# One-hot tile of the second layer's fetch: VectorE's compare replaced by ScalarE's square and relu

**Trace summary.** How to read it: one execution, slowest core, us unless ns; L and a number is a source line. 1 busy time by engine, 2 the same in 40 slices (tenths; PEclk the granted TensorE clock), 3 DMA queues, 4 the chain that set the end, 5 groups by cost and what they waited for, 6 DMA issues and landing times. The chain is left out here.

```text
span 3580.6 us, 94162 instructions
## 1 busy us (share of the span) xinstructions
PE 2316.8 (65%) x31556; PEld 1777.7 (50%) x31556; DVE 2614.4 (73%) x4979; ACT 1270.2 (35%) x3255; POOL 2150.0 (60%) x2075
## 2 busy tenths in 40 slices
PE   2687888888806888888888298883233333288644
PEld 1577777777703444444444298882122222177532
DVE  2499999999837999999998398993344444389632
ACT  0366666666603444444444022221222222011011
POOL 0188888888816777777777288881677777211100
PEclk9999999999957787777877599995555555599855
DMA  3344444444441111111112654552211111344400
GB/s 50 91 66 69 64 66 69 62 68 69 61 66 35 25 27 26 25 29 25 25 28 22 68 87 74 81 83 25 31 23 24 23 23 24 72 84 83 103 0 5
DMA packets 388292, 177.26 MB, mean 50 GB/s; under 512 B 306451, under 2 KB 342259, under 8 KB 388214
## 3 DMA queue, kind: packets, MB, share of 16 engines
q0 software_dynamic: 127376, 49.28, 16.6%
q1 hardware_dynamic: 260870, 127.47, 15.9%
HBM read 135.34 MB, written 41.24 MB: 49 GB/s over the span
## 5 line engine op out<-in xcount | busy, mean ns | idle before, releaser
L739 POOL DMA_INDIRECT l_src<-w_rows_s,w_to x416 | 699.4, 1681 | 161.7 <-issue 119.1
L753 DVE TENSOR_SCALAR w_oh<-w_row_s,node_id 128x1024 bf16<-128x1024 f16 x1325 | 565.5, 493 | 12.2 <-DMA w_emb<-in_embU 11.8
L1676 PE MATMUL w_pg<-w_wa,w_featT 64*128 64x384 f32 x1680 | 480.5, 677 | 121.5 <-DVE w_prod L1543 118.7
L886 PE MATMUL w_p_g<-h2p,w_oh 128*128 128x96 bf16 x10600 | 490.3, 207 | 104.9 <-DVE w_oh L753 104.9
L2611 POOL DMA_INDIRECT n_xg<-t_x,n_idx x432 | 407.7, 944 | 224.1 <-issue 125.8
L886 PEld LDWEIGHTS w_p_g<-h2p,w_oh 128*128 128x128 bf16 x10600 | 465.8, 99 | 137.2 <-DVE w_oh L753 120.4
L1429 POOL DMA_INDIRECT w_xg<-t_x,w_idx x432 | 417.3, 966 | 163.6 <-issue 153.8
L1543 DVE TENSOR_TENSOR w_prod<-w_pg,hid 128x768 f32<-128x768 f32 x416 | 394.6, 948 | 25.1 <-PE w_pg L1676 25.1
L1971 POOL DMA_INDIRECT l_src<-w_rows,w_to x156 | 343.2, 2200 | 85.3 <-issue 42.5
L1552 DVE TENSOR_REDUCE w_out<-w_prod 128x48 f32<-128x768 f32 x416 | 383.5, 942 | 0.0
L1676 PEld LDWEIGHTS w_pg<-w_wa,w_featT 64*128 64x128 f32 x1680 | 171.1, 238 | 294.7 <-DVE w_prod L1543 251.4
(11 more groups left out here) (322 smaller groups left out, 4164.5 us busy)
## 6 DMA issues: line engine op xcount, KB each, us to landing
w_row_s<-src_row SPq DMA_DIRECT2D x108, 256.0 KB
w_row_d<-dst_rel SPq DMA_DIRECT2D x108, 256.0 KB
w_row<-dst_rel SPq DMA_DIRECT2D x108, 256.0 KB
w_feat<-in_edge_feat SPq DMA_DIRECT2D x54, 128.0 KB
w_xg<-t_x,w_idx POOLq DMA_INDIRECT x432, 2.4
n_xg<-t_x,n_idx POOLq DMA_INDIRECT x432
l_dst<-w_rows POOLq DMA_DIRECT2D x52, 132.0 KB, 3.4
l_src<-w_rows_s,w_to POOLq DMA_INDIRECT x416
```

The costliest lines, as they stand in the source:

```text
L739: pool.indirect_dma_start(out=t.l0_src[n][:], out_offset=bass.IndirectOffsetOnAxis(ap=to[b][:, u:u + 1], axis=0), in_=rows_s[b][:, u, :], ...
L753: ins_ = dve.tensor_scalar(oh[c][:, j, :], row_s[b][:], t.node_id[:, c * BC + j:c * BC + j + 1], None, ALU.is_equal)
L886: mm = pe.matmul(p_g[b][:, u, :], oh[c][:, j, u * P:(u + 1) * P], t.h2p[:, c * BC + j].rearrange("p a d -> p (a d)"), start=False, stop=False)
L1676: pe.matmul(p_g[u % 2][:, h, 0:HALF], x[r:r + 64], wa[r:r + 64].rearrange("k m w c -> k (m w c)"), start=True, stop=True).then_inc(g_done, 1)
```

**Starting point.**

| what | value |
|---|---|
| median of three runs | 3583.92 us (3579.2 to 3585.41) |
| profiled execution | 3582.23 us, its span 3580.6 us |
| loop of the second layer, stretch read | 1110 to 1960 us, 850 us |
| VectorE busy in it | 824.38 us |
| TensorE busy in it, granted clock | 710.23 us, 0.78 |
| GpSimd busy in it | 615.08 us |
| ScalarE busy in it | 398.74 us |

**Task.**

```python
def _forward(x, edge_src, edge_dst, edge_vec, emb, norm, W1, W2):
    xs = jnp.concatenate([x[edge_src, :8], x[edge_dst, :8]], axis=1)
    xv = jnp.concatenate([x[edge_src, 8:].reshape(E, 8, 3), x[edge_dst, 8:].reshape(E, 8, 3)], axis=1)
    y1, y2 = _sph(edge_vec)
    h = 2.0 ** 0.5 * jax.nn.relu(emb @ W1 / 10.0 ** 0.5)
    w = (h @ W2 / 16.0 ** 0.5).reshape(E, 7, MUL, MOUT)
    ...
    edge_ftr = jnp.concatenate([s_act, (gates[:, :, None] * v_out).reshape(E, 24)], axis=1) * norm[:, None]
    return jax.ops.segment_sum(edge_ftr, edge_dst, num_segments=N)
```

**Patch.** VectorE's `match_at`, one compare over 128x1024, is taken out. ScalarE makes the same tile in two activations: the square of (row - lane) into a new 32-bit tile `apart`, and relu(1 - that) into `at`. ScalarE makes the tiles of the first two groups before its loop, and in the loop that of group g+2 in every second quad, between the tanh and the `components` of that quad.

```diff
     @block.vector
     def _(dve):
+        dve.tensor_scalar(lane_neg[:], t.lane[:], -1.0, None, ALU.mult).then_inc(lane_done, 1)
...
-        def match_at(g, b, turn):
-
-            dve.wait_ge(loaded[b], turn * (16 * LOADS))
-            dve.tensor_scalar(at[b][:].rearrange("p u e -> p (u e)"), row[b][:], t.lane[:, 0:1], None,
-                              ALU.is_equal).then_inc(at_done, 1)
...
-        match_at(0, 0, 1)
         dots(0, 0, 0, 16 * QUAD, 1, first_step)
...
                 multiply(0)
-                if half == 0:
-                    dve.wait_ge(fetched, g * 2 + 2)
-                    match_at(g + 1, 1 - b, i + (b + 1))
                 dots((q + 1) % 4, q + 1, i * 2 + (q + 1) // 2, (i + (2 if q == 3 else 1)) * (16 * QUAD),
...
-        dve.wait_ge(fetched, NG * 2 + 2)
-        match_at(NG + 1, 1, NITER + 1)
...
     @block.scalar
+        def match_at(g, b, turn):
+
+            act.wait_ge(loaded[b], turn * (16 * LOADS))
+            act.activation(apart[:], row[b][:], ACT.Square, bias=lane_neg[:, 0:1]).then_inc(apart_done, 1)
+            act.wait_ge(apart_done, g + 1)
+            act.activation(at[b][:].rearrange("p u e -> p (u e)"), apart[:], ACT.Relu, bias=1.0,
+                           scale=-1.0).then_inc(at_done, 1)
+
+        act.wait_ge(lane_done, 1)
+        match_at(0, 0, 1)
+        act.wait_ge(at_done, 1)
+        match_at(1, 1, 1)
         match_of(0, 0, 0, 1)
...
                                ACT.Tanh).then_inc(tanh_done, 1)
+                if q % 2 == 1:
+                    act.wait_ge(fetched, i * 4 + (q + 1))
+                    act.wait_ge(at_done, i * 2 + (b + 2))
+                    match_at(i * 2 + (b + 2), b, i + 2)
                 act.wait_ge(placed, i * 4 + (q + 3))
                 components((q + 2) % 4, q, (i + (2 if q >= 2 else 1)) * (16 * QUAD))
```

More of the change, by code:

```diff
@@ L1365, in l1_edges_windows @@
     act_step, pool_step = k.sem("w1_act"), k.sem("w1_pool")
+    lane_done, apart_done = k.sem("w1_lane"), k.sem("w1_apart")
     tanh_done, msg_done, mm_done, dve_step = k.sem("w1_tanh"), k.sem("w1_msg"), k.sem("w1_mm"), k.sem("w1_dve")
@@ L1383, in l1_edges_windows @@
     off = k.sb("w1_off", [P, QUAD, P], F32, ctx)
+    apart, lane_neg = k.sb("w1_apart", [P, GROUP], F32, ctx), k.sb("w1_lane_neg", [P, 1], F32, ctx)
     prod = [k.sb(f"w1_prod{i}", [P, 2, HALF // MUL, MUL], F32, ctx) for i in range(QUAD)]
```

**Estimate beforehand.** The prediction took TensorE's chain to set the end in 40 of the groups: 24 us lost there, 6 us gained in the other 12, +18 us in sum, two thirds of it taken; 3596 us, range 3574 to 3610.

**After the run.** The kernel now needs 0.81% more time.

| | before | with the change |
|---|---|---|
| median, six runs each | 3582.42 us (3574.34 to 3587.63) | 3611.53 us (3599.66 to 3617.97) |
| ratio | 1 | 1.0081, 95% interval 1.006 to 1.0101 |
| profiled execution, span | 3582.23, 3580.6 us | 3615.34, 3613.7 us |
| granted clock in the second layer's loop, 1110 to 1910 us | 0.78 | 0.76 |

The kernel became 29 us slower, 0.8%. From the first multiply of the first quad to that of the last, worked out from the timelines, the loop took 854.1 us before and 886.5 after: +32.4 us, so the loss lies in the loop.

A forecast was written before the change was run, and what follows sets the result against it.

The forecast's parts named there:

- The compare's 27.5 us lie in VectorE's chain, and are the most to be won.: Second layer's loop, VectorE busiest: 52 compares of 0.529 us, 27.5 us, the most to gain if nothing else ends later.
- The pair takes 2.1 us and the turn begins 0.6 us later.: ScalarE ahead of the components: two 1,024-column activations at 1.04 us each; the turn waits for ScalarE, some 0.6 us later.
- VectorE's 40 waits for TensorE stand at the multiply that follows the quad with the compare.: Second layer's loop: VectorE waits 40 times, 0.53 us each, for TensorE's products, so TensorE's chain sets the end there.
- In 40 groups, those that wait already, the later turn costs 0.6 us each; in the other 12 the compare's 0.53 us is gained; two thirds of the sum of 18 us count.: Second layer's loop: 24 us lost in 40 groups, 6 us gained in 12; two thirds of +18 us taken.
- The strongest way to end not slower: TensorE's chain has more slack than the waits show; half the groups keep their 0.53 us, others lose nothing: 3570 us.
- The discount of a third: On the loop's sum of +18 us: only two thirds taken, since the waits come and go with TensorE's clock.

**Why the prediction had the direction right and the size wrong.**

The main cause of the 29 us: ScalarE's square and relu stand ahead of the components that TensorE's turn waits for, so the turn begins 0.71 us later in every second quad, behind 1.3 us of idle TensorE instead of 0.57; and in 45 of the 52 groups (34 before) what follows runs at a low granted clock, 0.52 on the mean over the 3 us from the turn's start (0.56 before), so that the turn, the product, the fetch and the sums outlast VectorE's work. It takes both: in 6 of the other 7 groups the turn was as late and the clock full, and the quad took 7.68 us, where the kernel before took 9.00 us in its 34 slow groups and 8.39 in the rest. With six transposes that compute nothing in about 1 us of the gap, the turn as late as ever, the kernel went from 1.0081 of the time before to 0.9898 of it.

- *The compare's 27.5 us lie in VectorE's chain, and are the most to be won.* Near: with transposes filling the gap in both kernels the change is worth 25 us. As an upper bound it was too low: with the square and relu behind the components the kernel took 3542.85 us against 3578.32, 35 us less. There the granted clock in the loop was 0.85 and not 0.78, and VectorE's waits for TensorE fell from 25 to 20 us besides.
- *The pair takes 2.1 us and the turn begins 0.6 us later.* Right: 1.14 and 1.06 us, and on the mean 0.71 us (from 2.51 to 3.22 us after the quad's first multiply). The Trainium skill, "ScalarE: Activation LUTs", section "What ACT_TABLE_LOAD costs", gives an activation with a bias from a tile about 280 ns and 0.833 ns a column, and 186 ns in place of 280 with constants; by that the two take 1133 and 1039 ns (an estimate), and the trace agrees with 1141 and 1057.
- *VectorE's 40 waits for TensorE stand at the multiply that follows the quad with the compare.* Nearly: 34 of the 41 in the whole loop, 18.9 of 25.1 us; the other 7 stand at that quad's own first multiply.
- *In 40 groups, those that wait already, the later turn costs 0.6 us each; in the other 12 the compare's 0.53 us is gained; two thirds of the sum of 18 us count.* This step failed. Its two prices were near: in the groups where VectorE waits for TensorE behind it, the quad with the pair took 9.73 us on the mean instead of 9.00, and in the others 7.68 instead of 8.39. But it took the number of slow groups as given, and the change itself made them more: 45 instead of 34 (and 45 too where the square and relu were added to the kernel before, with its compare kept). Each of these 11 costs 2.05 us (9.73 less 7.68), together 22.5 us, and no term of the sum has them. The rest of it, +0.73 us in 34 groups and -0.71 us in 18, is +12 us; all in all the quads with the pair became 35 us longer, the other quads 2.5 us shorter, and the loop 32.4 us longer. The discount of a third, for a clock that comes and goes, went the wrong way. So +12 us was forecast where +29 us came, just above the range. That the forecast equals the rest of the sum is luck: it came from 40 groups, not 34, and from the discount.
- *The strongest way to end not slower*, slack in TensorE's chain, did not come about by itself. The slack is there at the full clock: 7 groups had it as the change stands, and with the gap filled by transposes all 52 did: none waited for the next quad's first product.

Transposes that compute nothing raised the granted clock in the loop from 0.76 to 0.94. The Trainium skill, "TensorE: Matmul & The Clock Gate", section "What's actually happening", says that "the default state is throttled, and activity releases the throttle"; the runs agree.

What stays open: why the clock was full behind the same gap in 6 groups and low in 45 (the loop's first had no such gap). The transposes raised the clock in other quads too, so how much of the loss belongs to the gap ahead of this one turn, and how much to the slow stretches it leaves further on, was not separated.

**What to carry to other kernels.**

Before work is moved to an engine with time to spare, look at what that engine does next and who waits for it: with the same two activations behind the components and not ahead of them, the kernel was 35 us faster than before instead of 29 us slower. Where TensorE's waits already come with a granted clock below 1, don't price a later start as a shift of a fixed chain alone: here 11 more groups became slow besides, and these made 22.5 of the 35 us by which the quads with the pair became longer. Whether the clock is the cause can be tested by filling the gap with matmuls whose result nobody reads.

**What the runs showed of the hardware.**

With a gap of 1.3 us on TensorE in every second quad, the granted clock over the 3 us behind it was 0.50 to 0.63 in 45 groups and 1.00 in 6; with a gap of at most 0.6 us, in the kernel before, it was 0.56 on the mean in 34 groups and 0.82 in 18. TensorE's longest gap in the loop was 1.67 us in both kernels, so the half clock came here without a longer pause. Six transposes of 128x128 a group, 55 us of added TensorE work in all between 1107 and 1920 us, made the kernel faster: TensorE's busy time in the same 800 us fell from 651 to 621 us while the matmuls rose from 3721 to 4343, some 300 of them the transposes. Busy time must be read beside the clock: the same product took 1.65 us at the granted clock 0.50 and 0.92 us at 1.00.
